# Another order for the weights, projections and first query tiles at the start of a fused decoder layer

## What was changed

It concerns the prologue and the first three steps of batch 0. The second half of batch 0's x is loaded after the projection weights instead of ahead of them. TensorE fuses the projection weights before it transposes the first normalised half, and does the four projection products of a half in a row. The bias row is computed by itself, in its own bank, with its own semaphore. The context is transposed and the keys of the context are made in other banks and at another place. On VectorE the parts of `x1_half` become functions of their own, and the sums and statistics of the second half are interleaved with the low parts of the keys. The statistics of batch 1 and the two clears move from ahead of tile 0's maximum into steps 1 and 2 of the batch. Gate products 0 and 1 move ahead of tile 0's logits, and the keys of the second half move from step 1 to step 2, between the logits of tiles 2 and 3. The normalisation of the second half (`norm2_tiles`) moves into the batch on ScalarE. The five `keep_warm` matmuls ahead of `y_half(0, 1)` go away, and the three of step 1 become three after the logits of tile 0. GpSimd's loop over the first batches is unrolled.

```diff
@@ -27,7 +27,8 @@
 WARM_UP = (12, 7)
-FIRST_WARM = 5
+FIRST_WARM = 3
+FIRST_LOGITS = (2, 3)
@@ -70,6 +71,7 @@
     KEYS_BANK = (1, 6)
+    FIRST_GATES = [[], [], [], [], [4, 5], [], [6, 7], [], [], []]
     GATES = [[0, 1], [2, 3], [], [], [4, 5], [], [6, 7], [], [], []]
@@ -196,6 +198,9 @@
             return isinstance(b, int) and b == 0
+        def keys_bank(b, h):
+            return 4 if is_first(b) and h == 0 else KEYS_BANK[h]
+
         def over(t, *shape):
...
@@ -389,9 +396,9 @@
             load(0, (winv, rows(Winv)), (rkq[:, :, 0:R], rows(W_b)), (rkq[:, :, 3 * R:4 * R], rows(V_b)))
-            load_x(0, (1,))
             load(1, (wq, rows(WQ)), (wk, rows(WK)), (rkq[:, :, 4 * R:5 * R], rows(V_t)), (rkq[:, :, R:2 * R], rows(W_t)),
                  (xt[:], rows(X_t)))
+            load_x(0, (1,))
             load(2, (wo, rows(WO)), (ub2[:, :, 0:R], rows(U_b)), (ut[:], rows(U_t)),
@@ -562,9 +569,12 @@
             def batch(b, more, ahead=False):
-                sum_half(b, 0)
+                if not is_first(b):
+                    sum_half(b, 0)
                 values_half(b, 1)
                 base_tiles(b, (0, 1))
+                if is_first(b):
+                    rstd_half(3, 1)
                 base_tiles(b, (2, 3))
@@ -609,16 +619,17 @@
             rstd_half(1, 1)
-            pool.wait_ge(prep_ev, 3)
+            pool.wait_ge(s_bias_row, 1)
             bias_half(0, 0)
             bias_half(0, 1)
             factors_half(0, 0)
+            pool.wait_ge(w_in[3], 16 * 6)
+            pool.wait_ge(s_tri, 2)
+            values_half(0, 0)
+            sum_half(0, 0)
             factors_half(0, 1)
             rstd_half(2, 0)
-            rstd_half(3, 1)
-            pool.wait_ge(w_in[3], 16 * 6)
-            values_half(0, 0)
-            with pool.Fori(0, B - 2) as b:
+            for b in range(B - 2):
                 batch(b, True, ahead=True)
...
@@ -832,11 +849,19 @@
                 for i in range(TPB + 2):
+                    if is_first(b) and i == 1:
+                        norm2_tiles(b, HALF, HALF + 2)
                     if i < TPB:
                         exp_tile(b, i)
+                    if is_first(b) and i == 0:
+                        gate_tile(b, 0)
+                    if is_first(b) and i == 1:
+                        norm2_tiles(b, HALF + 2, TPB).then_inc(s_nrm, 1)
+                    if is_first(b) and i == 2:
+                        gate_tile(b, 1)
                     if 1 <= i <= TPB:
                         turn_tile(b, i - 1)
-                    if more and i in (2, 5):
+                    if more and i in (2, 5) and not (is_first(b) and i == 2):
                         xnT_half(b * 2 + (2 + i // 5), i // 5)
@@ -846,14 +871,20 @@
                         x_high(1, 1, 7)
-                    for t in GATES[i]:
+                    for t in FIRST_GATES[i] if is_first(b) else GATES[i]:
                         gate_tile(b, t)
-                    if i == 1:
+                    if i == 1 and not is_first(b):
                         keys_half(b, 1)
                     if i == (3 if more else 2):
                         hid_half(b, 1)
                     if more:
-                        if i in (1, 4):
+                        if is_first(b) and i == 2:
+                            xn_half(b + 1, 2, 0)
+                            keys_half(b, 1)
+                            gate_tile(b, 2)
+                            gate_tile(b, 3)
+                            xnT_half(2, 0)
+                        if i in (1, 4) and not (is_first(b) and i == 1):
                             xn_half(b + 1, b * 2 + (2 + i // 4), i // 4)
...
@@ -895,49 +925,50 @@
             last.then_inc(prep_ev, 1)
+            xnT_half(0, 0)
+            for h in range(2):
+                act.wait_ge(s_inv_spread, h + 1)
+                a.activation(inv_row[R:2 * R, h * HTOK:(h + 1) * HTOK], ps[R:2 * R, 4 + h, :], ACT.Copy).then_inc(s_inv_row, 1)
+            act.wait_ge(prep_mm, 3)
+            a.activation(woT, ps[:, 2, :].rearrange("p (j n) -> p j n", j=KD), ACT.Copy).then_inc(prep_ev, 1)
             act.wait_ge(s_rstd1, 2)
             carry()
             for i in range(HALF):
                 last = a.activation(xn1[:, i, :], X[:, HALF + i, :], ACT.Identity,
                                     bias=shift1[:, HALF + i:HALF + i + 1], scale=rstd1[:, HALF + i:HALF + i + 1])
             last.then_inc(s_xn, 1)
-            for h in range(2):
-                act.wait_ge(s_inv_spread, h + 1)
-                a.activation(inv_row[R:2 * R, h * HTOK:(h + 1) * HTOK], ps[R:2 * R, 4 + h, :], ACT.Copy).then_inc(s_inv_row, 1)
-            act.wait_ge(prep_mm, 3)
-            a.activation(woT, ps[:, 2, :].rearrange("p (j n) -> p j n", j=KD), ACT.Copy).then_inc(prep_ev, 1)
+            act.wait_ge(s_bias_made, 1)
+            a.activation(bias_row[:], ps[:, 3, 0:D], ACT.Copy).then_inc(s_bias_row, 1)
+            act.wait_ge(prep_mm, 4)
+            a.activation(out_w[:], ps[:, 2, 0:D], ACT.Copy).then_inc(prep_ev, 1)
             for j in range(2):
                 act.wait_ge(s_xn_turned, 2 + (j + 1))
                 a.activation(xnT1_h[:, :, j * 2 * P:(j + 1) * 2 * P],
                              ps[:, j, :].rearrange("p (k n) -> p k n", k=KD), ACT.Copy).then_inc(s_xnT_h, 1)
-            act.wait_ge(prep_mm, 4)
-            a.activation(out_w[:], ps[:, 2, 0:D], ACT.Copy)
-            a.activation(bias_row[:], ps[:, 2, D:2 * D], ACT.Copy).then_inc(prep_ev, 1)
             act.wait_ge(prep_mm, 5)
             for k in range(KD):
-                last = a.activation(ctxT[:, k, :], ps[:, 6 + k, 0:B * C], ACT.Copy)
+                last = a.activation(ctxT[:, k, :], ps[:, 4 + k, 0:B * C], ACT.Copy)
             last.then_inc(prep_ev, 1)
+            act.wait_ge(prep_mm, 6)
+            a.activation(gwT_h, ps[:, 2, :].rearrange("p (j n) -> p j n", j=KD), ACT.Copy).then_inc(prep_ev, 1)
             act.wait_ge(prep_v, 5)
             for m in range(KD):
                 a.activation(att_w[:, m, :], att_wT[:, m, :], ACT.Copy, scale=norm_col[:, m:m + 1])
                 last = a.activation(att_h[:, m, :], att_wT[:, m, :], ACT.Copy, scale=norm_col[:, m:m + 1])
             last.then_inc(s_att_w, 1)
-            act.wait_ge(prep_mm, 7)
-            a.activation(gwT_h, ps[:, 2, :].rearrange("p (j n) -> p j n", j=KD), ACT.Copy).then_inc(prep_ev, 1)
             norm2_half(0, 0)
+            nT_pair(0, 0, FIRST_NT_BANK)
+            nT_pair(0, 1, FIRST_NT_BANK)
             act.wait_ge(prep_mm, 8)
             for m in range(KD):
-                last = a.activation(ctx_keys[:, m, :], ps[:, 6 + m, 0:B * C], ACT.Copy)
+                last = a.activation(ctx_keys[:, m, :], ps[:, m, 0:B * C], ACT.Copy)
             last.then_inc(prep_ev, 1)
-            nT_pair(0, 0, FIRST_NT_BANK)
-            nT_pair(0, 1, FIRST_NT_BANK)
             act.wait_ge(prep_ev, 6)
             if PAD:
                 a.activation(keys_h[:, :, 0:PAD], ctx_keys[:, :, 0:PAD], ACT.Copy)
             a.activation(keys_h[:, :, PAD:OWN], ctx_keys[:, :, 0:C], ACT.Copy).then_inc(s_ctx_keys_h, 1)
             hid_half(0, 0)
             keys_half(0, 0)
-            norm2_half(0, 1)
             for b in range(B - 2):
@@ -1071,17 +1102,21 @@
                 last.then_inc(prep_mm, 1)
-            def make_out_w():
+            def make_bias_row():
                 pe.wait_ge(prep_v, 3)
                 pe.wait_ge(prep_ev, 2)
                 for k in range(KD):
-                    mm(ps[:, 2, 0:D], ub2[:, k, :], woT[:, k, :], start=(k == 0), stop=(k == KD - 1))
+                    last = mm(ps[:, 3, 0:D], bt[:, k:k + 1].broadcast_to([P, P]), woT[:, k, :], start=(k == 0), stop=(k == KD - 1))
+                last.then_inc(s_bias_made, 1)
+
+            def make_out_w():
                 for k in range(KD):
-                    last = mm(ps[:, 2, D:2 * D], bt[:, k:k + 1].broadcast_to([P, P]), woT[:, k, :], start=(k == 0), stop=(k == KD - 1))
+                    last = mm(ps[:, 2, 0:D], ub2[:, k, :], woT[:, k, :], start=(k == 0), stop=(k == KD - 1))
                 last.then_inc(prep_mm, 1)
             def make_att_w():
                 pe.wait_ge(w_in[3], 16 * 6)
+                pe.wait_ge(s_bias_row, 1)
                 for m in range(KD):
@@ -1090,18 +1125,18 @@
                 pe.wait_ge(w_in[4], 16)
-                pe.wait_ge(s_proj_used, 2)
+                pe.wait_ge(s_proj_used, 4)
                 for k in range(KD):
                     for b in range(B):
-                        last = turn(ps[:, 6 + k, b * C:(b + 1) * C], ctx_rows[:, b, k * P:(k + 1) * P], ident[0:C, 0:C])
+                        last = turn(ps[:, 4 + k, b * C:(b + 1) * C], ctx_rows[:, b, k * P:(k + 1) * P], ident[0:C, 0:C])
                 last.then_inc(prep_mm, 1)
             def make_ctx_keys():
                 pe.wait_ge(prep_v, 5)
-                pe.wait_ge(s_x1, HALF)
+                pe.wait_ge(s_proj_used, 6)
```

(111 more changed lines are left out.)

## What the kernel has to compute

```python
def attn(x, ...):                      # x is layer-normalised
    Q, K = x @ WQ.T, x @ WK.T
    invQ, invK = Q @ Winv.T, K @ Winv.T
    z = cumsum(x, axis=1) / counts
    fwd_r = Q @ V_b * cumsum(K @ W_b, axis=1)
    inv_r = cumsum(invK @ V_b, axis=1) * (invQ @ W_b)
    tri_r = Q @ V_t * cumsum(K @ W_t, axis=1) * (z @ X_t)
    out = ((fwd_r @ U_b.T + counts * bias_b) + alpha_bi * (inv_r @ U_b.T + counts * bias_b)
           + alpha_tri * (tri_r @ U_t.T + counts * bias_t)) / counts
    return out @ WO.T
def xattn(h, memory, ...):             # h is layer-normalised
    n = rmsnorm(h) * norm_w
    pool = concat([n, memory])
    p = softmax(causal(n @ q_w.T @ (pool @ k_w.T).T / sqrt(256)))
    a = sigmoid(h @ gate_w.T + gate_b)
    return (1 - a) * h + a * (p @ pool)
def ffn(h, ...):                       # h is layer-normalised
    return fp4_linear(silu(fp4_linear(h, w_gate)) * fp4_linear(h, w_up), w_down)
x = x + attn(layernorm(x)); x = x + xattn(layernorm(x), ctx); x = x + ffn(layernorm(x))
```

## Where the time went without the edit

| | before |
|---|---|
| median of 3 runs (lowest to highest) | 545.34 us (544.75 to 546.62) |
| time of the profiled execution | 544.99 us |
| span of its trace | 543.2 us |
| TensorE matmul busy | 523.3 us, 96% |
| VectorE busy | 449.6 us, 83% |
| GpSimd busy | 409.6 us, 75% |
| ScalarE busy | 343.2 us, 63% |
| chain of work that ended last | TensorE 70%, VectorE 15%, issue 7%, ScalarE 5%, GpSimd 2% |

### Profiler output for the unedited kernel

The page is one execution under the profiler, slowest core; times in us unless marked ns, Lnnn a source line. Parts: engine busy times, 40 slices in busy tenths (PEclk is TensorE's granted clock), DMA queues, the critical chain, the costliest instruction groups (busy, mean ns, idle before and its releaser), DMA issues.

```text
span 543.2 us, 10677 instructions
## 1 busy us (share of the span) xinstructions
PE 523.3 (96%) x3089; PEld 455.9 (84%) x3089; DVE 449.6 (83%) x1118; ACT 343.2 (63%) x811; POOL 409.6 (75%) x639
## 2 busy tenths in 40 slices
PE   7998899999999999999999998999999999999997
PEld 4876688888888888888888887898899999999996
DVE  3688579786797957978679779998899999999986
ACT  3555544747446266553486666887778888888763
POOL 4156938949769499498796938889988888888864
PEclk9998999999999999999999999999999999999999
DMA  8621300000000000000000000000000000000001
GB/s 245 190 89 48 113 1 1 1 2 1 1 1 0 2 1 1 2 0 2 1 2 1 0 1 1 1 19 20 19 20 20 19 19 19 20 24 24 21 19 49
DMA packets 16130, 13.86 MB, mean 26 GB/s; under 512 B 3883, under 2 KB 15839, under 8 KB 16095
## 3 DMA queue, kind: packets, MB, share of 16 engines
q1 hardware_dynamic: 16095, 13.43, 8.1%
HBM read 9.23 MB, written 4.19 MB: 25 GB/s over the span
## 4 chain that ended last, share of the span: by engine, by line
PE 70%; DVE 15%; issue 7%; ACT 5%; POOL 2%; DVEq 0%; ACTq 0%; POOLq 0%
PE ps L1031 16%; PE ps L1033 15%; PE ps L1032 15%; PE ps L1230 10%; PE ps L1410 3%; PE ps L1218 2%; PE ps L1228 2%; ACT xn_sums L714 1%; PE ps L1149 1%; DVE X L1558 1%; DVE gz L1574 1%; PE ps L1278 1%; PE ps L1121 1%; DVE parts L1498 1%; DVE st L1562 1%
## 5 line engine op out<-in xcount | busy, mean ns | idle before, releaser
L1031 PE MATMUL ps<-keys_h,nT_h 128*128 128x256 f32 (+6 forms) x272 | 85.9, 316 | 2.7 <-DVE keys_l L1498 1.9
L1033 PE MATMUL ps<-keys_h,nT_l 128*128 128x256 f32 (+6 forms) x272 | 83.1, 306 | 0.0
L1032 PE MATMUL ps<-keys_l,nT_h 128*128 128x256 f32 (+6 forms) x272 | 83.1, 306 | 0.0
L1031 PE MATMUL ps<-parts,xq_parts 128*128 128x512 f32 (+1 forms) x192 | 74.5, 388 | 0.0
L1033 PE MATMUL ps<-parts,xq_parts 128*128 128x512 f32 (+1 forms) x192 | 72.0, 375 | 0.0
L1032 PE MATMUL ps<-parts,xq_parts 128*128 128x512 f32 (+1 forms) x192 | 71.7, 373 | 0.0
L1230 PE MATMUL ps<-V,probT 128*128 128x256 f32 x288 | 67.4, 379 | 0.0
L757 ACT ACTIVATE prob<-ps,nbias 128x205 f32<-128x205 f32 (+7 forms) x32 | 25.7, 804 | 60.7 <-DVE nbias L1580 60.6
L1230 PEld LDWEIGHTS ps<-V,probT 128*128 128x128 f32 x288 | 54.5, 189 | 7.7
L1031 PEld LDWEIGHTS ps<-keys_h,nT_h 128*128 128x128 f32 x272 | 51.3, 188 | 7.1 <-DVE keys_l L1498 2.3
L1032 PEld LDWEIGHTS ps<-keys_l,nT_h 128*128 128x128 f32 x272 | 51.4, 189 | 3.3
(11 more groups left out here) (236 smaller groups left out, 1595.4 us busy)
## 6 DMA issues: line engine op xcount, KB each, us to landing
X<-in_x_dram SPq DMA_DIRECT2D x8, 512.0 KB, 4.4
out_dram<-X SPq DMA_DIRECT2D x32, 128.0 KB, 1.7
early<-in_L_ffn_w_down_dram SPq DMA_DIRECT2D x1, 704.0 KB, 6.7
early<-in_L_ffn_w_gate_dram SPq DMA_DIRECT2D x1, 640.0 KB, 4.5
early<-in_L_ffn_w_up_dram SPq DMA_DIRECT2D x1, 640.0 KB, 5.7
ctx_rows<-in_ctx_dram SPq DMA_DIRECT2D x1, 308.0 KB
early<-in_L_attn_Winv_dram SPq DMA_DIRECT2D x1, 256.0 KB, 3.9
early<-in_L_attn_WQ_dram SPq DMA_DIRECT2D x1, 256.0 KB, 4.6
```

What stands on the lines that cost most here:

```text
L1031: mm(o, wh, mh, start=start, stop=False, **kw)
L1032: mm(o, wh, ml, start=False, stop=False, **kw)
L1033: return mm(o, wl, mh, start=False, stop=stop, **kw)
```

## Expected

The prediction took TensorE to bound the kernel over most of its span. Its terms, 2.0 + 1.2 + 0.7 + 0.8 - 1.0 = 3.7 us, led from 545.3 to 541.6 us, range 538.0 to 545.2 us.

## On the chip

The kernel now needs 1.1% less time.

The changed kernel takes 540.13 us (median of 4 runs, 539.0 to 540.71) against 545.14 us before, a ratio of 0.9893 (95% interval 0.9871 to 0.9914): 5.0 us less by the medians and 5.8 by the ratio, where 3.7 were forecast. The span of the profiled execution goes from 543.2 to 538.4 us.

The account below looks back on a forecast made before the run.

Parts of the forecast that it names:

- The time won is kept, as TensorE is dense later: Whole kernel: TensorE bounds most of the span, and where it is dense, time won in the prologue is kept to the end.
- Statistics out of the chain: VectorE between first keys and tile 0's maximum: removing statistics and clears could win up to 3 us, 2.0 us counted.
- Gate products as filling: TensorE's wait for the first keys: gate products 0 and 1 fill most of it, winning 1.2 us.
- The clock: TensorE after the wait for the first keys: with it filled, half of the half-clock loss comes back, 0.7 us.
- Projection weights fused ahead of the first transposes: TensorE's 1.2 us wait for the first normalised tiles: fusing the weights there fills part of it, winning 0.8 us.
- The wait for the second half's low part grows by 1 us: Second half's normalisation stands behind exponentials and gates, so the wait for it grows by about 1 us, a loss.
- The way to 547.5 us: Steps 1 and 2: statistics, normalisation and keys pile up, 2.2 us wait grows to some 7; chance of slower 0.12.

## Afterwards

### Why the prediction was right

The main cause of the 5.0 us: VectorE no longer does batch 1's layer-norm statistics and two clears between the first keys and the first row maximum, so TensorE starts tile 1's logits at 48.13 instead of 51.47 us, with the gate products already done and its clock at full speed. With the statistics put back alone the kernel took 544.83 us, and of the gain over the kernel before 1.6 of 5.8 us are left by the ratios, 1.2 of 5.0 by the medians. The move is not sufficient: made alone in the kernel before, it gained nothing (545.87 against 545.49 us). What it needs besides is not isolated. It is not only that the gate products stood between the two tiles there, for with only these put back the changed kernel still took 541.65 us, 4.3 us less than the kernel before by the medians.

Point by point:

- **The time won is kept, as TensorE is dense later.** Right. The lead is 4.55 us at tile 5's maximum (79.90 against 84.45 us) and 4.8 us in the span.
- **Statistics out of the chain: 2.0 us counted of 3 possible.** Right in mechanism and size. From tile 0's logits to tile 1's the time falls from 4.83 to 2.88 us when the gate products stay between the two (the run with these put back), and to 2.01 us without them. The reason given for counting less than 3 did not hold: the statistics that come back behind tiles 1 and 2 took nothing off, for tile 1's logits to tile 5's maximum became 1.2 us shorter, not longer.
- **Gate products as filling: 1.2 us.** Right, with an uncertain size. With them put back behind tile 0's logits the kernel took 541.65 us, 1.2 us more by the ratios, whose 95% intervals overlap; in the traces tile 1's logits then come 0.87 us later behind tile 0's. With the statistics put back too, they cost nothing more (544.29 against 544.83 us).
- **The clock: 0.7 us, half of the loss seen at 45 to 50 us.** The reading was wrong. In the kernel before, the half clock fell on gate products that ended before VectorE and ScalarE let tile 1 begin (TensorE waited another 0.82 us there), so it cost nothing where it was seen. Its other runs fit this: on one chip five with a mean granted clock of 1.000 over the span took 545.48 to 545.69 us, and of 15 with 0.997 nine took 544.77 to 545.98 us and six 547.20 to 547.29 us, so that a like loss of clock went with no loss of time in some runs and with about 1.6 us in others. And a full clock is worth something in the new order: with the statistics back, TensorE waits 3.5 us and then runs at a granted clock of 0.66 from 50 to 55 us; with that wait filled by 12 more unread matmuls the clock stays at 1.00, and the kernel takes 543.0 instead of 544.83 us, 1.3 us less by the ratios. The trace prices it at 1.5 us (33.31 against 31.78 us from tile 1's logits to tile 5's maximum). The Trainium skill, in "TensorE: Matmul & The Clock Gate" under "HAM oscillation — how this bites in real kernels", describes this: a wait lets the clock fall, and the work behind the wait pays. This pair of runs agrees.
- **Projection weights fused ahead of the first transposes: 0.8 us.** Neither shown nor refuted. TensorE fills the old wait of 1.2 us, but the first projections start at 16.32 instead of 16.54 us, since they now wait 0.7 instead of 0.3 us for VectorE's low parts, and up to tile 0's logits 0.5 us is won in these two traces. Five other profiles with the new prologue have those logits at 45.1 to 46.0 us, and a second one with the old has them at 46.52 us: the whole new prologue is worth 0.4 to 1.5 us by these traces, this part of it is not told apart, and no run undoes it.
- **The wait for the second half's low part grows by 1 us.** Wrong in its sign, and the step that failed: TensorE's wait fell from 2.2 to 0.7 us. The second half's normalisation does end later on ScalarE (51.58 instead of 49.41 us), but still ahead of its transposes (52.52 us), which did not wait for it. I did not look at what VectorE does ahead of the low part. In the kernel before it did two gates there and waited for their products on TensorE, so that the low part started 3.28 us after the transposes; now those products stand ahead of the transposes, the second gate behind the low part, and it starts 1.27 us after them. All six profiles with the new order have 1.26 to 1.32 us and a wait of 0.7 us, also the one in which tile 2's logits no longer fill the time ahead of the transposes; both with the old order have 3.28 and 2.2 us. So the order of the gates, and not more filling, is what goes with the shorter wait; no run changes it by itself. The 1.2 us after tile 1's logits fit this wait, which is 1.5 us shorter, and are not priced further.
- **The way to 547.5 us: work piles up in steps 1 and 2.** It did not come: from tile 1's logits to batch 1's projections TensorE waits 0.4, 0.7 and 0.8 us.

The sum was 3.7 us and 5.0 were measured, and part of that closeness is luck. Up to tile 0's logits 0.8 was counted and the traces have 0.5; from there to tile 1's logits 3.9 was counted (statistics, gate products and clock) and they have 2.8; behind that -1.0 was counted and they have +1.2. The clock's term and the last one were off in opposite directions.

### What to carry to other kernels

An engine that works in program order delays everything behind an instruction, so look at what stands between the last input of a critical step and that step on its engine, and move what nobody needs yet behind it; here 4.1 us of statistics and clears stood ahead of a maximum of 0.24 us, and two gates stood ahead of a low part that TensorE waited 2.2 us for. Do this for every wait in the stretch, and run each move alone as well as undone: the move of the statistics was worth 4.3 us by the ratios when undone in the changed kernel, and nothing alone in the kernel before (ratio 1.0003). Before counting a half clock as a loss, see whether the slow work ended before what it had to wait for anyway.

### What was unexpected of the hardware

The length of one wait did not say whether the clock would fall. TensorE's clock fell to half (1.2 GHz) behind waits of 1.9 us (kernel before, at 46.6 us) and 2.2 us (statistics moved alone, at 56.85 us), and stayed at full speed (2.4 GHz) behind a wait of 2.4 us (gate products put back, at 45.8 us) and behind one of 2.2 us (kernel before, at 58.05 us). Products of 256 columns start every 0.21 us in the slow stretches and every 0.117 us in the fast ones. The Trainium skill, in "TensorE: Matmul & The Clock Gate" under "Wait — 56ns, not 53.3ns?", has the spacing of a cold array as the columns over 1.2 GHz, which gives an estimate of 0.213 us for 256; the slow stretches here agree.
